# Handing over the turned probabilities in halves of 512 columns

## What was changed

The turning signals after its first four transposes (`p_half`) and after all eight (`p_turned`). ScalarE rounds each half of 512 columns when its signal has come, VectorE subtracts each half when that is rounded, and `prob_use` waits before each of its two groups of three matmuls for that half's low part. `pT_hi_ok` and `pT_lo_ok` now count halves, so every wait on them counts two per unit. Buffers, banks and the order of the operations on each engine stay.

```diff
+        p_half = sem("p_half"); p_turned = sem("p_turned"); ...
             def prob_low(w):
-                dve.wait_ge(pT_hi_ok, w + 1)
-                nc.vector.tensor_tensor(pT_lo, pT_ps[:, :], pT_hi.bitcast(f32), ALU.subtract).then_inc(pT_lo_ok, 1)
+                for k in range(2):
+                    dve.wait_ge(pT_hi_ok, 2 * w + k + 1)
+                    cols = slice(512 * k, 512 * k + 512)
+                    nc.vector.tensor_tensor(pT_lo[:, cols], pT_ps[:, cols], pT_hi[:, cols].bitcast(f32), ALU.subtract)\
+                      .then_inc(pT_lo_ok, 1)
...
             def prob_high(w):
-                act.wait_ge(p_turned, w + 1)
-                nc.scalar.activation(pT_hi, pT_ps[:, :], ACT.Copy).then_inc(pT_hi_ok, 1)
+                for k in range(2):
+                    if k == 0:
+                        act.wait_ge(p_half, w + 1)
+                    else:
+                        act.wait_ge(p_turned, w + 1)
+                    cols = slice(512 * k, 512 * k + 512)
+                    nc.scalar.activation(pT_hi[:, cols], pT_ps[:, cols], ACT.Copy).then_inc(pT_hi_ok, 1)
...
             def prob_turn(w):
                 pe.wait_ge(exp_ok, GB * b + 7 + i)
-                wait(pe, pT_lo_ok, w)
                 for k in range(2):
+                    wait(pe, pT_lo_ok, 2 * w - 1 + k)
                     col = P * (2 * (v % 4) + k)
                     for j in range(CT):
                         last = tr(pT_ps[:, 512 * k + P * j:512 * k + P * (j + 1)],
                                   slot[slot_of[b][j][i]][:, col:col + P], ident[:, :])
-                last.then_inc(p_turned, 1)
+                    last.then_inc(p_half if k == 0 else p_turned, 1)
...
             def prob_use(w):
-                pe.wait_ge(pT_lo_ok, w + 1)
                 if v == 0:
                     wait(pe, o_out, b)
                 for k in range(2):
+                    pe.wait_ge(pT_lo_ok, 2 * w + k + 1)
                     t = HT * g + 2 * v + k
...
-                          ("y", 7): (pT_lo_ok, ONE), ("y", 0): (pT_lo_ok, ONE), ("y", 1): (o_out, 16),
+                          ("y", 7): (pT_lo_ok, 2 * ONE), ("y", 0): (pT_lo_ok, 2 * ONE), ("y", 1): (o_out, 16),
```

More of the change, by code:

```diff
@@ L141, in preln_attention_graph_kernel @@
         sco_raw = sem("sco_raw"); sco_out = sem("sco_out"); max_ok = sem("max_ok"); exp_ok = sem("exp_ok")
-        p_turned = sem("p_turned"); pT_hi_ok = sem("pT_hi_ok"); pT_lo_ok = sem("pT_lo_ok")
+        p_half = sem("p_half"); p_turned = sem("p_turned"); pT_hi_ok = sem("pT_hi_ok"); pT_lo_ok = sem("pT_lo_ok")
         pv_done = sem("pv_done"); o_out = sem("o_out"); att_raw = sem("att_raw"); att_ok = sem("att_ok")
```

## The program it belongs to

```python
h = relu(layernorm(x))
S = (h @ W_l) @ (h @ W_r).T                    # 4096 x 4096
O = (softmax(S) @ h) @ W_h @ W_g
x = x + adj @ h + gamma * O
h = relu(layernorm(x))
scale = sum(d_list * filt * d_list, axis=0)
x = x + adj @ (scale[:, None] * (adj @ (h @ weight))) + bias
```

## Where the time went without the edit

| what | value |
|---|---|
| time, median of 3 | 1101.35 us |
| the profiled execution's own time | 1101.46 us |
| its span in the profile | 1099.7 us |
| PE (matmul) busy | 1062.2 us, 97% |
| PEld (weight load) busy | 873.4 us, 79% |
| DVE (VectorE) busy | 842.9 us, 77% |
| ACT (ScalarE) busy | 712.1 us, 65% |
| POOL (GpSimd) busy | 331.3 us, 30% |
| granted TensorE clock, mean | 0.99 of full speed |
| chain that ended last | PE 78%, DVE 10%, ACT 6%, issue 4% |

### Profiler output for the unedited kernel

How to read it: one execution, slowest core, us unless ns; L and a number is a source line. 1 busy time by engine, 2 the same in 40 slices (tenths; PEclk the granted TensorE clock), 3 DMA queues, 4 the chain that set the end, 5 groups by cost and what they waited for, 6 DMA issues and landing times.

```text
span 1099.7 us, 14578 instructions
## 1 busy us (share of the span) xinstructions
PE 1062.2 (97%) x5266; PEld 873.4 (79%) x5266; DVE 842.9 (77%) x1208; ACT 712.1 (65%) x905; POOL 331.3 (30%) x151
## 2 busy tenths in 40 slices
PE   4799999999999999999999999999999999999998
PEld 3588888888888787887888888887878888878876
DVE  5877787788777877878878787778886666588876
ACT  4755667557566666666666765857884555577774
POOL 1454444544544545444545445201000000000000
PEclk7899999999999999999999999999999999999999
DMA  9368878978978888789779779687998676699991
GB/s 206 97 184 224 217 193 213 246 192 210 249 201 214 236 209 227 215 208 235 209 204 239 219 199 325 217 357 312 414 358 314 245 273 230 240 341 391 393 360 39
DMA packets 120727, 270.93 MB, mean 246 GB/s; under 512 B 8016, under 2 KB 94800, under 8 KB 113232
## 3 DMA queue, kind: packets, MB, share of 16 engines
q1 hardware_dynamic: 115760, 267.77, 79.4%
q10 hardware_dynamic: 4896, 2.23, 0.7%
HBM read 195.00 MB, written 74.97 MB: 246 GB/s over the span
## 4 chain that ended last, share of the span: by engine, by line
PE 78%; DVE 10%; ACT 6%; issue 4%; ACTq 1%; POOL 0%; DMA 0%; DVEq 0%
PE bank L933 13%; PE bank L944 9%; PE bank L957 6%; PE bank L959 5%; PE bank L958 5%; PE bank L972 5%; PE bank L974 5%; PE bank L973 5%; PE bank L1039 4%; PE bank L1041 4%; PE bank L1040 4%; PE bank L1044 4%; PE bank L1046 3%; PE bank L1045 3%; DVE probT L519 2%
## 5 line engine op out<-in xcount | busy, mean ns | idle before, releaser
L366 POOL TENSOR_TENSOR asplit<-turned,asplit 128x1024 fp32r<-128x1024 f32 x128 | 306.3, 2393 | 330.3 <-ACT asplit L730 329.7
L734 ACT ACTIVATE probT<-bank 128x1024 fp32r<-128x1024 f32 x128 | 131.3, 1026 | 216.2 <-PE bank L944 216.2
L519 DVE TENSOR_TENSOR probT<-bank,probT 128x1024 fp32r<-128x1024 f32 x128 | 156.3, 1221 | 74.6 <-ACT probT L734 73.6
L933 PE MATMUL bank<-keys,qsplit 128*128 128x512 f32 x768 | 202.4, 400 | 6.3 <-DVE slots L495 4.9
L495 DVE TENSOR_SCALAR_CACHE_REDUCE slots<-bank 128x1024 f32<-128x1024 f32 x128 | 156.3, 1221 | 67.4 <-PE bank L933 65.2
L933 PEld LDWEIGHTS bank<-keys,qsplit 128*128 128x128 f32 x768 | 143.9, 191 | 37.4 <-issue 3.3
L515 DVE STREAM_TRANSPOSE turned<-adj_raw 128x1024 f32<-128x1024 f32 x128 | 159.0, 1242 | 2.1 <-DMA adjT<-turned 1.1
L730 ACT ACTIVATE asplit<-turned 128x1024 fp32r<-128x1024 f32 x128 | 134.4, 1050 | 29.4 <-PE bank L974 29.4
L743 ACT ACTIVATE slots<-slots,small 128x1024 f32<-128x1024 f32 x128 | 146.3, 1143 | 4.0 <-DVE small L502 4.0
L944 PEld LDWEIGHTS bank<-ident,slots 128*128 128x128 f32 x1024 | 120.1, 141 | 17.8 <-ACT slots L743 1.0
L944 PE MATMUL bank<-ident,slots 128*128 128x128 f32 x1024 | 133.2, 273 | 0.2 <-ACT slots L743 0.2
(11 more groups left out here) (156 smaller groups left out, 1785.7 us busy)
## 6 DMA issues: line engine op xcount, KB each, us to landing
adj_raw<-in_adj_dram SPq DMA_DIRECT2D x128, 512.0 KB, 8.5
adjT<-turned SPq DMA_DIRECT2D x128, 512.0 KB, 5.2
slots<-adjT SPq DMA_DIRECT2D x32, 2048.0 KB, 9.7
adj_raw<-adjT SPq DMA_DIRECT2D x24, 2048.0 KB, 9.4
xw_dram<-xw_new SPq DMA_DIRECT2D x14, 256.0 KB, 8.0
xb<-in_x_dram SPq DMA_DIRECT2D x32, 64.0 KB, 6.5
x_dram<-xb SPq DMA_DIRECT2D x8, 256.0 KB, 6.6
keys<-xw_dram SPq DMA_DIRECT2D x2, 1024.0 KB, 11.4
```

The source lines that it names most:

```text
L366: nc.gpsimd.tensor_tensor(a_lo[n % 2], turned[n % NT], a_hi[n % 2].bitcast(f32), ALU.subtract)\
L519: nc.vector.tensor_tensor(pT_lo, pT_ps[:, :], pT_hi.bitcast(f32), ALU.subtract).then_inc(pT_lo_ok, 1)
L933: last = mm(sco_ps[:, 512 * f:512 * (f + 1)], a, k[:, col:col + 512], start=s, stop=e)
```

## On the chip

New time over old: 0.9911, so faster.

The kernel with the halves took 1091.74 us (median of 4 runs, 1091.0 to 1092.39) against 1101.62 us for the kernel before beside it (1101.22 to 1102.64): 9.9 us less. The ratio is 0.9911, with a 95% interval of 0.9897 to 0.9925. The time lies inside the forecast range and 1.8 us under the forecast.

A forecast was written before the change was run, and what follows sets the result against it. TensorE was taken to bound the first pass, losing 10 to 11 us of 17.7 us waiting at the subtraction's hand-over. With 8 us won back and the second pass unchanged, it predicted 1093.5 us, range 1088.5 to 1100.

The forecast's parts named there:

- the hand-over from turning to use: First pass: turned, rounded by ScalarE, subtracted by VectorE, used; weight loads there idle 27.6 us, 17.7 us put to the subtraction.
- a first half that is ready 1.0 us earlier: Rounding and subtraction of the first half: ready after 0.59 + 0.65 = 1.24 us instead of 2.25 us.
- the earlier turning signal: Start of ScalarE's rounding: more than 1.0 us gained where the half turning comes before ScalarE is free.
- the 0.57 us that the half subtraction alone gives: VectorE's subtraction before the use: gain still 0.57 us where VectorE comes late for its own reasons.
- the rest of the loss: Part of the 10 to 11 us beyond the 8 us won back, expected to stay where VectorE does row work.
- 10 to 11 us lost at the hand-over and 8 won back: TensorE's waits for the subtraction in the first pass: 10 to 11 us lost, 8 us of it expected back.
- 60% of the loads' wait of 17.7 us: Share of the weight loads' wait counted as lost, from TensorE's 0.65 us idle at one late hand-over.
- The cost of splitting: Start-up per unit: 0.15 us on ScalarE, 0.08 to 0.15 us on VectorE; some 10 to 20 us over the kernel.
- The rival that did not come: VectorE, with 20 us added, late in row cycles; a quarter on the path: 1105 us; chance of slower 0.07.

## Looking back

### Why the prediction was right, and which terms were off

**Main cause.** TensorE begins on the first 512 low columns while VectorE still subtracts the second 512. With only the subtraction and its use in halves, and the rounding whole as before, the kernel took 1091.63 us against 1103.28 (ratio 0.9902), as much as the full change gains (0.9911). With the full change but TensorE waiting for both halves, it took 1100.66 against 1103.28 (0.9974). The weight loads of these products waited for the subtraction 35 times and 17.7 us before, and 3 times and 2.3 us after.

**What bounds the kernel.** The prediction said that TensorE bounds the first pass, and that the hand-over from turning to use is the loop that holds it up. That held: the uses of the turned probabilities lost 10.6 us less, and the last matmul came 9.0 us earlier. The Trainium skill, "Perfetto Trace Analysis", section "Identifying the Most-Contended Engine", says that matmul busy time isn't a good measure of how near TensorE is to its limit, and its section "Optimization Strategy" to look for the gaps on that engine and who ends them. The trace agrees: matmul busy stood at 97% in both kernels, and the gaps told the gain.

**The step that failed: where the time is won.** The prediction built the gain on a first half that is ready 1.0 us earlier, since rounding and subtraction overlap, and more by the earlier turning signal; the 0.57 us that the half subtraction alone gives was named in passing. The runs show the reverse. Without the early turning signal the kernel took 1092.75 us against 1103.28 (0.9905), nothing lost, and with the rounding whole as well 1091.63 us (0.9902). With rounding and subtraction overlapped but TensorE waiting for both halves, 2.6 us of the gain remain. The half subtraction is enough for nearly all of the 35 late uses. In 26 of them VectorE was late by itself, all but one by at most 0.34 us. Of the 9 that ScalarE made late, five were about 0.8 us late, and with the rounding whole 0.27 to 0.36 us of that remain in each. The prediction left the rest of the loss in the cycles with row work. That is where the three uses lie that are still waited for with the full change (1.5 us), but 23 of the 26 in such cycles went.

**The size of the gain.** Forecast were 10 to 11 us lost at the hand-over and 8 won back. Taken from the starts of the matmuls (products that wait for nothing start 0.23 us apart), the uses of the turned probabilities lost 13.9 us above that distance before and 3.3 after. So the share won back, three quarters, was forecast well, and the term that was too small is the loss. The prediction took 60% of the loads' wait of 17.7 us. Ahead of the uses 8.6 us were lost, half of that wait; what it had no term for is the 5.3 us inside the uses, of which 4.0 us went, 3.0 of them between the first and the second product. A cost that it did not foresee went the other way: 1.6 us were lost again in and ahead of the adjacency units. That the time came out 1.8 us from the forecast is in part luck, as these two misses work against each other.

**The cost of splitting.** The prediction added 0.15 us per unit on ScalarE and 0.08 to 0.15 us on VectorE, from the lengths of single 512-wide operations. Two that follow each other overlap: both together take 1.06 to 1.09 us on ScalarE, against 1.03 for the whole, and 1.25 to 1.29 us on VectorE, against 1.22, while the page's means of one half (595 and 678 ns) add up to more. Still the split is not free where the hand-over is on the path: both operations split and every hand-over kept whole took 1107.46 us against 1103.28, 4.2 us more. The Trainium skill, "ScalarE: Activation LUTs", section "What ACT_TABLE_LOAD costs", gives 186 ns + 0.833 ns per column, and an overlap of about 93 ns for operations in a row. The trace agrees within 3%: an estimate by that is 613 and 1039 ns for 512 and 1024 columns, with 595 and 1026 measured, and 2 x 595 - 1090 = 100 ns of overlap. The Trainium skill, "VectorE: DVE Perf Modes", section "The TRN2 errata — SBUF-src ops pay a fixed extra latency per instruction", gives (N+151)/0.96 ns for an fp32 addition of two tensors, 691 ns for 512 columns and, as an estimate by it, 1224 ns for 1024. The single operations agree (678 and 1221 ns). Two halves in a row would take twice 691 ns by that formula and took 1.25 to 1.29 us; the measurement decides.

**The rival that did not come.** The prediction's way to a slower kernel was that VectorE, with up to 20 us more work, falls behind in the row cycles. VectorE's idle time ahead of moving the scores grew from 67.4 to 107.0 us, so it has more room than before: it waits less for ScalarE (24.0 us in place of 73.6). What does push it behind is another order: with the subtraction moved ahead of the row work in the kernel before, it took 1113.78 us against 1103.74. By its trace most of that hangs on small operations of the row work, which then began beside a subtraction of GpSimd's and lasted 2.4 us in place of 0.16; no run shows this by itself.

### What to carry to other kernels

Where a chain of engines hands over a buffer late, ask of each late case which engine ended it, whether that engine had been waiting or at other work, and by how much it was late. The last hand-over stands behind every late engine; the earlier ones help only where an engine had waited for them. Here the last one (VectorE to TensorE) had the whole 10 us, and the first two added nothing to it, so one split operation would have done for two. And an engine that comes late because of other work in front isn't sure to be helped by moving that work behind: look first at which engine waits for the results of that work, and at what the other engines do at the time it would move to.

### What the runs showed of the hardware that was not expected

**After a wait TensorE loses time twice.** In the kernel before, two products of a use that wasn't waited for start 0.23 us apart (500.99 and 501.22); after a wait the second starts 0.34 us behind the first (506.31 and 506.65, and again 513.61 and 513.95). The further products are 0.23 us apart again. This came after nearly every waited use, 33 times. The time above the usual distance inside the uses sums to 5.3 us, 4.0 of it between the first and the second product, and to 1.3 us with the halves. The granted clock was at full speed there (1.00 from 80 to 600 us), that is its 2.4 GHz level, so it isn't the clock. What goes with it is the weight load of the first product:

```profile
500.77 0.19 PEld L957 LDWEIGHTS bank<-probT,stat_hi 128*128 128x128 f32 x1
500.99 0.39 PE L957 MATMUL bank<-probT,stat_hi 128*128 128x512 f32 x1
...
501.22 0.39 PE L958 MATMUL bank<-probT,stat_hi 128*128 128x512 f32 x1
...
503.12 0.19 PEld L972 LDWEIGHTS bank<-asplit,stat_hi 128*128 128x128 f32 x1
...
503.15 0.48 PE L972 MATMUL bank<-asplit,stat_hi 128*128 128x512 f32 x1
...
503.46 0.40 PE L973 MATMUL bank<-asplit,stat_hi 128*128 128x512 f32 x1
...
506.31 0.19 PEld L957 LDWEIGHTS bank<-probT,stat_hi 128*128 128x128 f32 x1 [0.61 <-DVE probT L519]
506.31 0.50 PE L957 MATMUL bank<-probT,stat_hi 128*128 128x512 f32 x1 [0.19 <-DVE probT L519]
...
506.65 0.39 PE L958 MATMUL bank<-probT,stat_hi 128*128 128x512 f32 x1
```

Where nothing was waited for it starts 0.22 us ahead of its product, after a wait together with it. Behind the transposes it starts only 0.03 us ahead, without any wait, and there too the second product comes late, 0.31 us behind the first, in all 113 places where adjacency products follow transposes. No experiment sets the lead of the load by itself, so this is a reading and not a shown cause. Each use that comes only just too late costs 0.11 us by this alone. It is a part of why the split with every hand-over whole took 4.2 us more: by the same distances its uses lost 18.7 us where the kernel before lost 13.9, and of these 4.8 us more 2.7 lie ahead of the uses and 2.1 inside them.

**A small VectorE operation can last as long as GpSimd's.** With the subtraction ahead of the row work, an operation of 128x4 elements that took 0.16 us before took 2.38 us; it began 0.01 us after the start of a GpSimd subtraction of 2.37 us (at 163.09 and 163.08) and ended 0.02 us after its end. Seven of the eight blocks have such an operation, at 2.34 to 2.40 us. A milder case is in the kernel before, where the first of these small operations (508.48 to 509.03) took 0.55 us beside a GpSimd subtraction that ended at 509.01.
